# Attention of layer 0: the add gives the PSUM slot back, casts one block later, q and k pairs in two buffers

## The edit

The projection's slot counts as empty when DVE's add is done (y_made), and the cast has a counter of its own (high_made); x_evac then counts only what ACT empties, with the numbers worked out by `emptied`. ACT's cast moves behind the exponential of j = 4 (j = 6 for the last part), DVE's lower part to j = 6 and 7 of the same head instead of the next head's j = 3. The q and k pairs have two buffers each, and their loads wait for the pair two before. The two integer conversions of a head stand at j = 3 and j = 5 instead of both at j = 3. Normalising a head stands ahead of the two maxima of j = 3, and one step of v's quantisation moves from j = 6 to j = 5. After the last sample, the eight parts have staging space of their own in the exp buffers.

```diff
-        qf, kf, vf = keep["q_pair"], keep["k_pair"], keep["v_in"]
+        qf = [keep["q_pair"], sb("q_pair1", [P, WIDE])]
+        kf = [keep["k_pair"], sb("k_pair1", [P, WIDE])]
+        vf = keep["v_in"]
...
+        by_act = lambda seq: [k for k in seq if k[0] != "proj"]
...
+        def emptied(b, key, first=False):
+
+            n = by_act(keys(b, first)).index(key) + 1
+            return 1 + n if first else b * EPER + 1 - EMISS + n
...
+        def lows(h, j, first):
+            if first or h == 0:
+                return []
+            return [h - 1] if j == 6 else [7] if j == 7 and h == 7 else []
...
-                    if not (isinstance(g, int) and g == 0):
-                        sp.wait_ge(q_int, 4 * g)
...
+                    i = hp % 2
+                    if not (isinstance(g, int) and g < 2):
+                        sp.wait_ge(q_int, 4 * (g - 1))
...
                     load_pair(b, 2, 4 * b + 2)
+                    load_pair(b, 3, 4 * b + 3)
                     stores = (lambda ms: None) if first else (lambda ms: [store(b - 1, m) for m in ms])
                     stores([0])
-                    load_pair(b, 3, 4 * b + 3)
+                    if not last:
+                        load_pair(b + 1, 0, 4 * b + 4)
                     stores([1, 2])
                     if not last:
-                        load_pair(b + 1, 0, 4 * b + 4)
-                    stores([3, 4])
-                    if not last:
                         load_pair(b + 1, 1, 4 * b + 5)
-                    stores([5, 6, 7])
+                    stores([3, 4, 5, 6, 7])
...
-                def free_x(n):
-                    if not (isinstance(n, int) and n < 2):
-                        pe.wait_ge(x_evac, n - 1)
...
+                def free_x(b, key, first):
+
+                    seq = keys(b, first)
+                    i = seq.index(key)
+                    if i >= 2 and seq[i - 2][0] == "proj":
+                        pe.wait_ge(y_made, 8 * (b - 1) + seq[i - 2][1] + 1)
+                    elif i >= 2:
+                        pe.wait_ge(x_evac, emptied(b, seq[i - 2], first))
...
-                    nc.scalar.activation(xh[m % 2][:], ys[m % 2][:], ACT.Copy).then_inc(x_evac, 1)
+                    nc.scalar.activation(dst, src, ACT.Copy).then_inc(high_made, 1)
...
-                            if j == 3 and h % 2 == 1 and not (last and h >= 5):
-                                for m in range(2):
-                                    integers(h + 3, m, 4 * b + (h + 3) // 2)
...
+                            if j in INTS and h % 2 == 1 and not (last and h >= 5):
+                                integers(h + 3, INTS.index(j), 4 * b + (h + 3) // 2, (h + 3) // 2)
...
+                            if not first and j == 4 and h > 0:
+                                high(b - 1, h - 1, xh[(h - 1) % 2][:], ys[(h - 1) % 2][:])
+                            if not first and j == 6 and h == 7:
+                                high(b - 1, 7, xh[1][:], ys[1][:])
...
-                VSTEPS = (0, 1, 2, 6)
+                VSTEPS = (0, 1, 2, 5)
...
+                            if j == 3 and not (first and h == 0):
+                                n_turn = None
+                                if ph % 2 == 0 and not (first and ph == 0):
+                                    n_turn = xnum(b, ("turn", (h - 3) // 2 % 4), first) + 1
+                                normalise(8 * b + h - 1, ph, n_turn)
                             for half in halves(b, h, j, last):
                                 maxima(*half)
-                            if j == 3:
-                                if not (last and h == 7):
-                                    max_of_parts(nb_, nh)
...
+                            if j == 3 and not (last and h == 7):
+                                max_of_parts(nb_, nh)
+                            for key in after(h, j, first, last):
+                                if key[0] == "proj":
+                                    m = key[1]
+                                    residual(b - 1, m, xnum(b, key), xslot(b, key, first), ys[m % 2][:], True)
+                            for m in lows(h, j, first):
+                                residual_low(b - 1, m, xl[m % 2][:], ys[m % 2][:], xh[m % 2][:])
```

More of the change, by code:

```diff
@@ L451, in attention0 @@
     VPARTS = 4
+    INTS = (3, 5)
     with ExitStack() as ctx:
@@ L503, in attention0 @@
         y_made = sem("c_y_made")
+        high_made = sem("c_high_made")
         res_done = sem("c_res_done")
@@ L525, in order, with keys @@
                     seq += [("st", h, j)] + after(h, j, first, last)
[L526 to L529, removed]
+            return seq
+        seq_first, seq_mid, seq_last = order(True, False), order(False, False), order(False, True)
+        by_act = lambda seq: [k for k in seq if k[0] != "proj"]
+        XPER, EPER = len(seq_mid), len(by_act(seq_mid))
+        XMISS, EMISS = XPER - len(seq_first), EPER - len(by_act(seq_first))
         assert XPER % 2 == 0
+        def keys(b, first=False):
+            return seq_first if first else seq_last if isinstance(b, int) and b == B - 1 else seq_mid
         def xpos(b, key, first=False):
-            if first:
-                return 1 + at_first[key]
-            return 1 - MISSING + (at_last if isinstance(b, int) and b == B - 1 else at_mid)[key]
+            return (1 if first else 1 - XMISS) + keys(b, first).index(key)
         def xnum(b, key, first=False):
             return xpos(b, key, True) if first else b * XPER + xpos(b, key)
+        def emptied(b, key, first=False):
+            n = by_act(keys(b, first)).index(key) + 1
+            return 1 + n if first else b * EPER + 1 - EMISS + n
         def xslot(b, key, first):
             return ps_x[xpos(b, key, first) % 2]
-        TAIL = 1 - MISSING + (B - 1) * XPER + len(at_last)
+        TAIL = 1 - XMISS + (B - 1) * XPER + len(seq_last)
+        TAIL_EMPTIED = 1 - EMISS + (B - 1) * EPER + len(by_act(seq_last))
         def samples(eng, body):
@@ L561, in halves @@
             return out
+        tail = [(t[:, 0:HALF], t[:, HALF:3 * HALF // 2].bitcast(FP16), t[:, 3 * HALF // 2:N].bitcast(FP16)) for t in ex]
         def flat(t):
@@ L575, in _ @@
                 nc.gpsimd.memset(zero_rows[:], 0.0)
-                for buf in (qf, kf):
+                for buf in qf + kf:
                     nc.gpsimd.memset(buf[:, N:WIDE], 0.0)
@@ L605, in body @@
                         for j in range(NB):
-                            remainder(b, h, j, xnum(b, ("st", h, j), first) + 1)
+                            remainder(b, h, j, emptied(b, ("st", h, j), first))
                             if j == 3 and not (last and h == 7):
@@ L632, in load_x, with store @@
                     sp.dma_start(xr[:], io["x"][bass.ds(b, 1)].rearrange("a (t p) n -> p (a t) n", p=P)).then_inc(xr_in, 16)
-                def store(b, m):
+                def store(b, m, staged=None):
                     sp.wait_ge(res_done, 8 * b + m + 1)
-                    for name, src in (("x1_scr", ys), ("x1_high", xh), ("x1_low", xl)):
+                    for name, src in zip(("x1_scr", "x1_high", "x1_low"), staged or (ys[m % 2][:], xh[m % 2][:], xl[m % 2][:])):
                         dst = io[name][bass.ds(b, 1), :, m // 2, (m % 2) * HALF:(m % 2 + 1) * HALF]
-                        sp.dma_start(dst.rearrange("a p n -> p (a n)"), src[m % 2][:]).then_inc(out_st[m % 2], 16)
+                        sp.dma_start(dst.rearrange("a p n -> p (a n)"), src).then_inc(out_st[m % 2], 16)
                 load_pair(0, 1, 1)
@@ L686, in scores, with rows @@
                                      start=True, stop=True).then_inc(s_ready, 1)
-                def free_x(n):
-                    if not (isinstance(n, int) and n < 2):
-                        pe.wait_ge(x_evac, n - 1)
-                def rows(b, h, n, slot):
-                    free_x(n)
+                def free_x(b, key, first):
[5 more added lines that the diff above has]
+                        pe.wait_ge(x_evac, emptied(b, seq[i - 2], first))
+                    elif first and i == 1:
+                        pe.wait_ge(x_evac, 1)
+                    elif not first:
+                        pe.wait_ge(x_evac, b * EPER + 1 - EMISS - 1 + i)
+                def rows(b, h, slot):
                     pe.wait_ge(split_max, 8 * b + h + 1)
@@ L701, in shifted @@
                 def shifted(b, h, j, first):
-                    n, slot = xnum(b, ("st", h, j), first), xslot(b, ("st", h, j), first)
-                    free_x(n)
+                    slot = xslot(b, ("st", h, j), first)
+                    free_x(b, ("st", h, j), first)
                     for half in range(2):
@@ L725, in weigh, with turn @@
                     last.then_inc(av_done, 1)
-                def turn(heads, n, slot):
-                    free_x(n)
+                def turn(heads, slot):
                     pe.wait_ge(o_norm, heads)
@@ L733, in turn, with project @@
```

(92 more changed lines are left out.)

29 lines of the change are left out of this document (14 added, 15 removed).

## The program it belongs to

```python
h = group_norm(xf, gn_w, gn_b)
qkv = jnp.einsum('oc,bct->bot', qkv_w, h) + qkv_b[None, :, None]
q, k, v = jnp.split(qkv.reshape(b * NUM_HEADS, -1, T), 3, axis=1)
q = fake_quant(q)
k = fake_quant(k)
v = fake_quant(v)
w = jnp.einsum('bct,bcs->bts', q * scale, k * scale)
w = jax.nn.softmax(w.astype(jnp.float32), axis=-1).astype(q.dtype)
a = jnp.einsum('bts,bcs->bct', w, v).reshape(b, c, T)
a = jnp.einsum('oc,bct->bot', proj_w, a) + proj_b[None, :, None]
return (xf + a).reshape(b, c, *spatial)
```

## Baseline

| What | Before |
|---|---|
| Median of 3 runs | 3819.6 us (3814.95 to 3820.2) |
| Profiled execution | 3817.63 us |
| Span of the trace | 3815.5 us |
| PE busy | 3389.0 us, 89% |
| DVE busy | 2083.9 us, 55% |
| ACT busy | 1601.7 us, 42% |
| POOL busy | 1308.6 us, 34% |
| exp_lo on POOL, 512 times | 1014.9 us, mean 2009 ns |
| max_parts on DVE, 1024 times | 655.5 us, mean 683 ns |
| exp on ACT, 512 times | 559.2 us, mean 1109 ns |
| projection matmuls on PE, 512 | 232.2 us, mean 599 ns |

### Its profile

The page is one execution under the profiler, slowest core; times in us unless marked ns, Lnnn a source line. Parts: engine busy times, 40 slices in busy tenths (PEclk is TensorE's granted clock), DMA queues, the critical chain, the costliest instruction groups (busy, mean ns, idle before and its releaser), DMA issues. The chain is left out here.

```text
span 3815.5 us, 72850 instructions
## 1 busy us (share of the span) xinstructions
PE 3389.0 (89%) x29386; PEld 2046.4 (54%) x29584; DVE 2083.9 (55%) x2904; ACT 1601.7 (42%) x1585; POOL 1308.6 (34%) x1061
## 2 busy tenths in 40 slices
PE   6999967788877888889879999999999999979995
PEld 3444423444444444445457766776677667754442
DVE  5666657787877888788213544264326432551123
ACT  4232316766766767667222333233323332321113
POOL 4010117888877888889200011001100110010001
PEclk9999988999999999999989999999999999989997
DMA  5333231112123121221577677767766776636697
GB/s 201 130 149 121 100 141 48 57 46 106 53 89 112 46 96 62 90 90 38 203 245 288 250 231 246 270 263 233 262 237 259 247 258 243 228 111 215 218 325 256
DMA packets 233707, 654.63 MB, mean 172 GB/s; under 512 B 23156, under 2 KB 111860, under 8 KB 205736
## 3 DMA queue, kind: packets, MB, share of 16 engines
q1 hardware_dynamic: 203440, 537.44, 40.8%
q0 software_dynamic: 29584, 112.21, 7.7%
q10 hardware_dynamic: 360, 0.37, 0.0%
HBM read 479.69 MB, written 169.86 MB: 170 GB/s over the span
## 5 line engine op out<-in xcount | busy, mean ns | idle before, releaser
L590 POOL TENSOR_TENSOR exp_lo<-exp 128x1024 bf16<-128x1024 f32 x512 | 1014.9, 2009 | 214.6 <-ACT exp L849 213.8
L904 DVE TENSOR_REDUCE max_parts<-ps_s 128x1 f32<-128x512 f32 x1024 | 655.5, 683 | 202.5 <-PE ps_s L684 179.9
L849 ACT ACTIVATE exp<-ps_x,score_scale 128x1024 f32<-128x1024 f32 x512 | 559.2, 1109 | 131.1 <-PE ps_x L706 122.8
L1271 PE MATMUL ps_x<-x_pair,w_qkv_high 128*128 128x512 f16 x1536 | 461.5, 382 | 33.6 <-ACT k_relu_t L1402 17.6
L1302 PE MATMUL ps_x<-rows_of_x,tap_band 64*64 64x256 f32 x7680 | 425.0, 378 | 0.9 <-issue 0.9
L684 PE MATMUL ps_s<-k_int,q_int 128*128 128x512 bf16 x915 | 323.5, 401 | 101.8 <-DVE max_parts L904 69.1
L1497 DVE STREAM_TRANSPOSE conv<-conv_of_x 128x1024 f32<-128x1024 f32 x96 | 184.9, 1927 | 396.6 <-ACT conv_of_x L1431 394.6
L1485 DVE STREAM_TRANSPOSE rows_of_x<-qkv 128x1024 f32<-128x1024 f32 x96 | 190.3, 1982 | 375.4 <-ACT qkv L1389 261.4
L706 PE MATMUL ps_x<-q_int,k_int 128*128 128x512 bf16 x935 | 299.5, 395 | 89.3 <-ACT x_high_stage L824 41.2
L1302 PEld LDWEIGHTS ps_x<-rows_of_x,tap_band 64*64 64x64 f32 x7680 | 310.2, 132 | 112.4 <-issue 2.8
L722 PE MATMUL ps_o<-v_int,exp 128*128 128x65 bf16 x4096 | 327.3, 196 | 41.0 <-DVE o_t L935 35.1
(11 more groups left out here) (159 smaller groups left out, 4979.7 us busy)
## 6 DMA issues: line engine op xcount, KB each, us to landing
x_pair<-x_high SPq DMA_DIRECT2D x96, 1024.0 KB, 5.0
x_pair<-x_low SPq DMA_DIRECT2D x96, 1024.0 KB, 8.2
tap_band<-tap_table_scr SPq DMA_DIRECT2D x384, 170.0 KB, 3.4
qk_scr<-qkv_stage SPq DMA_DIRECT2D x64, 512.0 KB, 2.6
k_relu_t_scr<-k_relu_t POOLq DMA_DIRECT2D x64, 512.0 KB, 7.2
k_relu_t_back<-k_relu_t_scr SPq DMA_DIRECT2D x64, 512.0 KB, 7.8
rows_of_x<-att_high_scr SPq DMA_DIRECT2D x32, 1024.0 KB, 5.9
rows_of_x<-att_low_scr SPq DMA_DIRECT2D x32, 1024.0 KB, 8.4
```

Of the source, the lines that this page charges most:

```text
L590: nc.gpsimd.tensor_tensor(ex_lo[j][:], ex[j][:], ex[j][:].bitcast(BF16)[:, 1::2], ALU.subtract).then_inc(lo_made, 1)
L849: nc.scalar.activation(ex[j][:], flat(xslot(b, key, first)[:]), ACT.Exp, scale=keep["score_scale"][:]).then_inc(x_evac, 1)
L904: nc.vector.tensor_reduce(part[h % 2][:, u // 2, u % 2:u % 2 + 1], ps_s[u % 2][:], AX.X, ALU.max).then_inc(s_max, 1)
L1271: last = nc.tensor.matmul(slot(key)[:, half, :], wt[u % 2][:, t, :], xt[m % 2][:, t, half * HALF:(half + 1) * HALF], start=(t == 0 and i = ...
```

## On the chip

Run time went down by 1.5%.

The kernel after takes 3759.9 us (median of 4 runs, 3755.22 to 3765.64), the kernel before 3818.7 us in the same comparison: a ratio of 0.9848, 95% interval 0.9831 to 0.9864, or 58.8 us less. The prediction said 3,738 us, 82 us less.

The account below looks back on a forecast made before the run. It took layer 0's attention as bound by four engines coupled through two ps_x and two ps_s PSUM slots. Terms of 40 to 55, 25 and 10 us made 75 to 90; taking 82 gave 3,738 us, range 3,690 to 3,790.

Parts of the forecast that it names:

- The second pair of q and k buffers: Layer 0 attention: removes ACT's wait for q and k, 32.2 us, which holds every engine in turn; about 25 us.
- Normalising ahead of the maxima: Layer 0 attention: shortens a PE wait of 35.1 us by perhaps 10 us.
- Giving the slot back at the add, the exponential ahead of the cast, and the lower part out of the add's way: At each head's projection in layer 0: 0.7 to 1 us a head, 40 to 55 us in 56 heads.
- the next scores lie ready: At each head's projection: ACT waits for DVE's add, 160.7 us in 53 heads, while next scores are ready in the other slot.
- the last of its three reasons: At the projection: DVE itself late in adds that did not wait for it, behind maxima, normalising and the lower part.
- busy shares of 80%: Layer 0 attention: the floor is far; engine busy shares of 80% would allow 250 us.
- The rival: Layer 0 attention: normalising first delays the maxima PE waits for by 0.4 us a head; near 3,835 us; slower given 0.04.
- Its other half: Layer 0 attention: DVE, not the slot, paces every block; with the delayed maxima, near 3,835 us; slower given 0.04.

## Review

### Why the prediction was right in direction and range, and too large in size

The kernel became 58.8 us faster (3818.7 to 3759.9 us), of which the traces show 52.5 us in the attention. The forecast was 82 us, within 3,690 to 3,790 us. That range is wide: the second pair of buffers and the normalising alone, at 3783.4 us, would have lain in it too, so the time within it says nothing for the rest of the reasoning. The forecast was a sum of three terms.

- The second pair of q and k buffers was taken to save 25 us, since ACT waited 32.2 us for their loads. With that part alone the kernel took 3797.3 us, 19.7 us less. Right, a little large: the load at the turn of each sample still comes late, behind those of x and v, and ACT still waited 13.5 us in that kernel, and 26.4 us in the kernel after, in 6 waits instead of 20.
- Normalising ahead of the maxima was taken to save 10 us of PE's 35.1 us of waits for it. Alone it gave 15.6 us (3801.3 us). Right in kind and small in size, and its place was not seen: all of it lies in the first sample (142.8 to 127.7 us), which has no projection to hide the normalising. There PE's waits for it fell by 13.3 us (21.4 to 8.1), and PE also ran faster: before, behind a stall of 3.56 us, the granted clock was 0.56 over 6 us, most of it at the lower level of 1.2 GHz, and a pair of matmuls took 1.04 instead of 0.59 us; over the whole sample the granted clock rose from 0.89 to 0.98. The Trainium skill, "TensorE: Matmul & The Clock Gate", section "HAM oscillation — how this bites in real kernels", describes such a loss behind a stall; this trace agrees.
- Giving the slot back at the add, the exponential ahead of the cast, and the lower part out of the add's way were taken together for 40 to 55 us, 0.7 to 1 us in each of 56 heads. Together with the split of the integers they gave 25.6 us (58.8 less the 33.2 us that pairs and normalising gave in one kernel, 3783.4 us); in the attention of the two traces it is 18.6 us. This is the step that failed, in its size and in its reason.

It failed in size because it priced every head alike (a sample has eight heads, h = 0 to 7). On top of pairs and normalising, in samples 1 to 6 (all samples but the first and the last), the heads with h = 2, 4, 6, which also quantise v, went from 20.2 to 18.9 us, those with h = 3 and 5 from 18.1 to 18.2, and in four of these six samples the last head from 21.2 to 21.9.

The reason put the slot first. Freeing it at the add instead of the cast, with the cast where it was, changed nothing: 3768.6 against 3767.5 us. PE's wait for the cast (13.4 us) went, and its wait for the exponential of the other slot grew from 57.2 to 76.6 us, for that exponential stands behind the same cast on ACT. Freed slot and late cast together brought 7.6 us by the medians, or 3.5 us in samples 1 to 6, since what the heads with h = 2, 4, 6 gained by them (0.8 us each) the others in part lost again. Nor did the next scores lie ready through ACT's wait for the add: PE computes them behind the 3.6 us of projection. In the kernel before they lay ready 1.2 to 1.8 us before the end of the add in 27 of 53 heads, those with a late add, and 0.3 to 0.6 us before it in the others; in the kernel after it is 0.3 to 0.6 us in all but one, and ACT idles for the scores instead (3.45 us in one head).

The main cause of the gain lies beside the slot, in three other parts of the change. The largest, with the buffer pairs close behind, is DVE's lower part, which before stood ahead of the add. Put back there in the kernel with slot and cast as before, it made 3767.5 into 3799.1 us, 31.6 us, of which the attention shows 23.8; taken away on top of pairs and normalising, with one step of v a block earlier, which was not tried alone, it brought 23.2 us (3783.4 to 3760.2), 19.1 of them in the attention. Each head with h = 2 to 6 became 0.7 to 1.0 us longer or shorter by it. With the lower part ahead of the add, PE waited 47.3 us for the cast to free the slot, and with it late 13.4 us: what looked like a price of the slot was DVE's order. The prediction named the lower part, as the last of its three reasons. Then come the buffer pairs with 19.7 us and the normalising with 15.6 us.

The kernel with pairs, normalising and the late lower part, and with slot, cast and integers as before, took 3760.2 us, as much as the full change with 3759.9. The split of the integers costs what slot and late cast bring: 7.3 us, seen where slot and cast are as before. Whether integers together would help the full change was not tried.

Part of what was missing is DVE's own limit, which the prediction set far off ("busy shares of 80%"). In the heads that also quantise v, DVE is busy 17.83 of 18.90 us. With v's steps cut to 64 elements for six samples the kernel took 3743.7 us, 16.2 us less, and these heads went to 18.0 us. What holds them there stays open. The heads with h = 3 and 5 take 18.2 us in both; with slot and cast as before they take 17.6 us.

The rival, normalising first as a delay to the maxima, near 3,835 us, did not show: with normalising first as the only change, samples 1 to 6 were 2.4 us longer, and 0.2 us on top of the buffer pairs. Its other half, that DVE paces the blocks, is true of the heads that quantise v, by 0.9 us each.

### What to carry to other kernels

When an engine waits for a sum that another engine makes, look first at what stands ahead of that sum in the other engine's order, and move what nobody waits for behind it: here that was worth 19 to 24 us of the attention, and giving the buffer back 0.6 us earlier nothing. Before counting a freed slot as a gain, ask which slot comes next and who frees that one; if the same engine does, the wait only changes its name. Average busy shares hide full stretches: take the window of one loop step, and price each kind of step by itself.

### What the runs showed of the hardware

- One and the same subtraction on DVE (128x512, two inputs in SBUF) took from 680 to 2085 ns in the kernel before, median 1676 ns. With this subtraction put back ahead of the add, one of 1.91 us began beside an exp_lo of POOL and ended 0.55 us behind it, and one of 0.69 us did not meet it. The Trainium skill, "SBUF — State Buffer", section "Who interferes with whom", calls the shared port pair of the two engines an exclusive lock; these two agree. The clamps of q_pair took 39.6 us in 32 instructions before and 57.4 us after, those of k_pair 47.3 and 43.6, with the same work; that this is exp_lo too is not shown.
- A stall of PE of 3.56 us was followed by 6 us with a granted clock of 0.56 (matmul pairs of 1.04 instead of 0.59 us). With normalising first as the only change, the first sample became 15.1 us shorter, PE's waits for o_t in it 13.3 us shorter (21.4 to 8.1), and its mean granted clock rose from 0.89 to 0.98.
